# A two-layer cross-attention and expert kernel: the key stack in four 16-row transfers, its ones and the query zeros by DMA, a weight in 96 rows

## What was changed

The key parts go to memory with a row pitch of T + 32 elements, and the third part goes there twice, so that two neighbouring slabs of `k_parts` always hold the parts of two combinations. The stack is read in four transfers of 16 rows, in 2 KB pieces. The combinations are taken in another order; the set is the same. The ones of rows 64 to 66 are copied by SP from the tile `ones`, and the zeros of `qs` by SP from rows 96 to 127 of `ks`, two copies of 32 rows a batch. POOL keeps the first fill of `ks` alone. SP's waits for `e_Y` now stand ahead of the third expert's weights; the copies of a batch count into `qs_in[b]`. The second group weight is padded to 96 rows on the host and loaded in 96 rows.

```diff
--- before.py
+++ after.py
@@ -32,6 +32,7 @@
 EPS = 1e-5
 
 E0, K0, CAP0, I0 = 64, 6, 64, 88
+I0P = 96
 SI = 2 * I0
 GE = 8
 NG = E0 // GE
@@ -40,7 +41,8 @@
 
 NH, HD = 16, 8
 PARTS_Q = (0, 1, 2, 0, 1, 2, 0, 1)
-PARTS_K = (0, 0, 0, 1, 1, 1, 2, 2)
+PARTS_K = (0, 1, 0, 1, 0, 1, 2, 2)
+KEY_SLABS = (0, 0, 0, 2)
 NCOMB = len(PARTS_Q)
 KROWS = NCOMB * HD
 VW = HD + 1
@@ -75,6 +77,7 @@
 
 SCALE1 = 1.0 / float(HD) ** 0.5
 SLOTS = LAG + 64 + 64 + 2
+KPAD = 32
 
 E1, F1 = 8, 512
 RING1 = 3
@@ -227,7 +230,7 @@
         wT = biased[0:3 * E1, :, :].rearrange("p c e -> p (c e)")[:, 0:512].bitcast(BF16)
 
         xn_dram = nc.dram_tensor("normalised", [T, P], F32, kind="Internal").ap()
-        kscratch = nc.dram_tensor("k_parts", [3, P, T], BF16, kind="Internal").ap()
+        kscratch = nc.dram_tensor("k_parts", [4, P, T + KPAD], BF16, kind="Internal").ap()
         qscratch = nc.dram_tensor("q_parts", [NB, 3, P, TB], BF16, kind="Internal").ap()
 
 
@@ -331,7 +334,7 @@
                 es = slice(g * GE, (g + 1) * GE)
                 sp.dma_start(big[:, at:at + GE * SI].rearrange("p (e i) -> p e i", e=GE),
                              w13_in[:, es, :]).then_inc(ld_w0[g], 16)
-                sp.dma_start(big[0:I0, at + GE * SI:at + WCOLS].rearrange("p (e d) -> p e d", e=GE),
+                sp.dma_start(big[0:I0P, at + GE * SI:at + WCOLS].rearrange("p (e d) -> p e d", e=GE),
                              w2_in[:, es, :]).then_inc(ld_w0[g], 16)
 
             def expert_weights(e):
@@ -355,17 +358,26 @@
             sp.wait_ge(k1_hi, 2)
             sp.wait_ge(k1_mid, 2)
             sp.wait_ge(k1_lo, 2)
-            sp.dma_start(kscratch.rearrange("j p t -> p j t"), parts[:, :, :]).then_inc(kd_out, 16)
-            sp.wait_ge(kd_out, 16)
+            sp.dma_start(kscratch[0:3].rearrange("j p t -> p j t")[:, :, 0:T], parts[:, :, :]
+                         ).then_inc(kd_out, 16)
+            sp.dma_start(kscratch[3, :, 0:T], parts[:, 2, :]).then_inc(kd_out, 16)
+            sp.wait_ge(kd_out, 32)
 
             def keys_stacked(i):
-                sp.dma_start(ks[i * HD:(i + 1) * HD, :, :],
-                             kscratch[PARTS_K[i]].rearrange("(d h) t -> d h t", d=HD)
+
+                rows = kscratch[KEY_SLABS[i]:KEY_SLABS[i] + 2].rearrange(
+                    "j (d h) t -> (j d) h t", d=HD)
+                sp.dma_start(ks[2 * i * HD:2 * (i + 1) * HD, :, :], rows[:, :, 0:T]
                              ).then_inc(ks_in, 16)
 
             sp.wait_ge(xn_out, 32)
-            for i in range(NCOMB):
+            for i in range(NCOMB // 2):
                 keys_stacked(i)
+
+            sp.wait_ge(c_all, 2)
+            for i in range(3):
+                sp.dma_start(ks[KROWS + i:KROWS + i + 1, :, :].rearrange("p h t -> p (h t)"),
+                             ones[:, :]).then_inc(ks_in, 16)
 
             for g in range(RING0, NG):
 
@@ -375,6 +387,18 @@
             sp.wait_ge(sh_sb, 4)
             for e in range(2):
                 expert_weights(e)
+
+            def query_zeros(b):
+
+                n = NH * TB // 2
+                for i in range(2):
+                    sp.dma_start(big[KROWS + 32 * i:KROWS + 32 * (i + 1), b * n:(b + 1) * n],
+                                 ks[P - 32:P, :, :].rearrange("p h t -> p (h t)").bitcast(F32)[:, 0:n]
+                                 ).then_inc(qs_in[b], 16)
+
+            for done, b in ((NG - 2, 3), (NG - 1, 0), (NG, 1), (NG, 2)):
+                sp.wait_ge(e_Y, done)
+                query_zeros(b)
             sp.wait_ge(e_PTv, NG)
             sp.wait_ge(e_PTa, NG)
             expert_weights(2)
@@ -405,7 +429,6 @@
 
             queries_stacked(0)
             queries_stacked(1)
-            sp.wait_ge(c_all, 1 + NB)
             for k in range(2 * NB):
                 maxima_stacked(k)
                 if k < 2:
@@ -484,7 +507,8 @@
                 pool.tensor_copy(parts[:, 1, half(h2)], (ra, rb)[h2][:, :]).then_inc(k1_mid, 1)
 
             pool.wait_ge(k1_mid, 2)
-            chained(pool.memset(ks[KROWS:P, :, :].bitcast(F32), 0.0))
+            pool.memset(ks[KROWS:P, :, :].bitcast(F32), 0.0).then_inc(c_all, 1)
+            pool.wait_ge(c_all, 2)
             power(2)
             power(3)
             pool.wait_ge(ln_rstd, 4)
@@ -510,21 +534,6 @@
                         out=xg[:, g % 2, j, :], out_offset=None, in_=xn_dram,
                         in_offset=bass.IndirectOffsetOnAxis(
                             ap=slot_token[:, g % NS, j:j + 1], axis=0)).then_inc(e_xg[g], 16)
-            ones_pair = 0x3F803F80
-            chained(pool.memset(ks[KROWS:KROWS + 3, :, :].bitcast(I32), ones_pair))
-
-            def query_zeros(b):
-
-                n = NH * TB // 2
-                pool.memset(big[KROWS:P, b * n:(b + 1) * n], 0.0).then_inc(c_all, 1)
-
-
-            pool.wait_ge(e_Y, NG - 2)
-            query_zeros(3)
-            pool.wait_ge(e_Y, NG)
-            for b in range(3):
-                query_zeros(b)
-            pool.wait_ge(c_all, 1 + NB)
             for step in range(4, 8):
                 power(step)
 
@@ -694,7 +703,7 @@
                 a.wait_ge(q1_res, b + 1)
                 a.copy(parts[:, 1, batch(b)], query_rest(b)).then_inc(q1_mid, 1)
 
-            a.wait_ge(kd_out, 16)
+            a.wait_ge(kd_out, 32)
             a.wait_ge(z_T, 1)
             norm_transposed(4)
             a.wait_ge(z_T, 2)
@@ -1042,7 +1051,7 @@
                 if m >= 2:
                     pe.wait_ge(a_max, m - 1)
                 if m % NH == 0:
-                    pe.wait_ge(qs_in[b], 48)
+                    pe.wait_ge(qs_in[b], 32 + 48)
                 for j in range(2):
                     h = 2 * hp + j
                     ins = mm(bank[m % 2][:, j * KV:(j + 1) * KV], qs[:, b, h, chunk(i)],
@@ -1112,9 +1121,8 @@
                 pe.wait_ge(a_onT, c + 1)
                 mm(bank[NORMED_BANK[c]][:, 0:P], onT[:, chunk(c)], packa[:, A_WO1:A_WO1 + P]).then_inc(a_out, 1)
 
-            pe.wait_ge(c_all, 1 + NB)
             pe.wait_ge(v1_sb, 3)
-            pe.wait_ge(ks_in, 16 * NCOMB)
+            pe.wait_ge(ks_in, 16 * (NCOMB // 2 + 3))
 
             def router_logits(h2):
                 pe.wait_ge(ln_tsb, 8 + h2 + 1)
@@ -1707,7 +1715,7 @@
         "bo": a["L1_xattn_bo"][None],
         "ws2": a["L0_ffn_ws2"].T.reshape(2, I0, P).transpose(1, 0, 2),
         "w13": cat([a["L0_ffn_w1"], a["L0_ffn_w3"]], axis=1).transpose(2, 0, 1),
-        "w2": a["L0_ffn_w2"].transpose(2, 0, 1),
+        "w2": np.pad(a["L0_ffn_w2"].transpose(2, 0, 1), ((0, I0P - I0), (0, 0), (0, 0))),
         "ew1": a["L1_ffn_W1"].transpose(1, 0, 2),
         "ew2": a["L1_ffn_W2"].reshape(E1, NF, P, P).transpose(2, 0, 1, 3),
     }
```

## The program it belongs to

```python
x = x + L0_xattn(layernorm(x), ctx, ...)   # one head of width 128
x = x + L0_ffn(layernorm(x), ...)          # 64 experts, top 6, at most 64 tokens each, and a shared expert
x = x + L1_xattn(layernorm(x), ctx, ...)   # 16 heads of width 8
x = x + L1_ffn(layernorm(x), ...)          # 8 experts, top 2, capacity 160
```

## The kernel as it stood

| | |
|---|---|
| median of three runs | 363.67 us |
| profiled execution, its own time | 365.13 us |
| span of that execution (first to last instruction) | 363.1 us |
| mean granted TensorE clock | 0.888 |
| PE busy | 296.1 us (82% of the span) |
| DVE busy | 249.8 us (69%) |
| ACT busy | 190.4 us (52%) |
| POOL busy | 132.5 us (36%) |
| chain that ended last | PE 59%, DVE 17%, DMA 8%, ACT 6%, issue 5%, POOL 3% |

### Its profile

The page is one execution under the profiler, slowest core; times in us unless marked ns, Lnnn a source line. Parts: engine busy times, 40 slices in busy tenths (PEclk is TensorE's granted clock), DMA queues, the critical chain, the costliest instruction groups (busy, mean ns, idle before and its releaser), DMA issues.

```text
span 363.1 us, 5707 instructions
## 1 busy us (share of the span) xinstructions
PE 296.1 (82%) x2004; PEld 197.9 (55%) x2004; DVE 249.8 (69%) x578; ACT 190.4 (52%) x351; POOL 132.5 (36%) x148
## 2 busy tenths in 40 slices
PE   1996826149999984885479999999988999999995
PEld 0575422134887873672114455544565777777773
DVE  3566893329477558418497778764679888998876
ACT  1364211030445551423135767676886888888881
POOL 5972454617444485044224401110103633353100
PEclk9998876555899998899556999999999999999998
DMA  7913356523588791000604200030000111000001
GB/s 218 287 47 116 61 70 87 74 29 30 117 174 157 145 234 35 28 31 23 130 10 103 62 5 2 3 120 1 0 2 0 65 53 58 0 3 0 0 2 59
DMA packets 12377, 23.96 MB, mean 66 GB/s; under 512 B 2020, under 2 KB 7036, under 8 KB 12029
## 3 DMA queue, kind: packets, MB, share of 16 engines
q1 hardware_dynamic: 10043, 20.39, 21.6%
q0 software_dynamic: 1024, 2.10, 6.3%
q10 hardware_dynamic: 1282, 1.12, 1.1%
HBM read 20.88 MB, written 2.62 MB: 65 GB/s over the span
## 4 chain that ended last, share of the span: by engine, by line
PE 59%; DVE 17%; DMA 8%; ACT 6%; issue 5%; POOL 3%; ACTq 0%; SPq 0%; DVEq 0%; POOLq 0%
PE bank L773 55%; DMA xg<-normalised,slot_token 5%; DVE score L1604 2%; DVE splits L1421 2%; DMA packc<-in_packc 2%; DMA big<-q_parts 1%; DVE pbuf L1393 1%; PE bank L966 1%; POOL big L519 1%; DVE xn L1271 1%; POOL xg L509 1%; POOL rstd L460 1%; PE bank L1102 1%; ACT frbuf L763 1%; ACT pbuf L767 1%
## 5 line engine op out<-in xcount | busy, mean ns | idle before, releaser
L773 PE MATMUL bank<-frbuf,splits 128*128 128x512 f32 x384 | 95.8, 399 | 1.3 <-DVE frbuf L1650 0.9
L773 PEld LDWEIGHTS bank<-frbuf,splits 128*128 128x128 f32 x384 | 69.7, 188 | 21.5 <-issue 5.3
L1650 DVE TENSOR_TENSOR frbuf<-pbuf,frbuf 128x512 fp32r<-128x512 f32 x64 | 52.5, 830 | 12.0 <-ACT pbuf L767 11.5
L509 POOL DMA_INDIRECT xg<-normalised,slot_token x32 | 37.0, 1157 | 43.6 <-DVE slot_token L1413 18.3
L1604 DVE TENSOR_REDUCE score<-bank 128x2 f32<-128x512 f32 x64 | 42.1, 687 | 14.6 <-PE bank L773 13.9
L763 ACT ACTIVATE frbuf<-bank,biases 128x512 fp32r<-128x512 f32 x64 | 44.2, 691 | 13.2 <-PE bank L773 9.8
L739 ACT ACTIVATE pbuf<-bank 128x512 f32<-128x512 f32 x64 | 37.1, 598 | 15.9 <-PE bank L773 15.6
L767 ACT ACTIVATE pbuf<-bank,biases 128x512 f32<-128x512 f32 x64 | 43.7, 683 | 0.0
L773 PE MATMUL bank<-ks,big 128*128 128x256 bf16 x128 | 29.4, 322 | 6.6 <-DVE score L1604 3.7
L554 POOL CAST splits<-ew 128x512 fp32r<-128x512 f32 x16 | 13.1, 818 | 45.8 <-PE bank L773 45.8
L678 ACT COPY gT<-bank 88x512 f32<-88x512 f32 x8 | 4.7, 582 | 45.4 <-PE bank L966 45.4
(11 more groups left out here) (193 smaller groups left out, 510.9 us busy)
## 6 DMA issues: line engine op xcount, KB each, us to landing
big<-in_w SPq DMA_DIRECT2D x8, 704.0 KB
ew<-in_ew SPq DMA_DIRECT2D x16, 256.0 KB, 3.3
big<-in_w SPq DMA_DIRECT2D x8, 352.0 KB
ks<-k_parts SPq DMA_DIRECT2D x8, 256.0 KB
big<-q_parts SPq DMA_DIRECT2D x8, 192.0 KB
k_parts<-parts SPq DMA_DIRECT2D x1, 768.0 KB, 3.9
x<-in_x SPq DMA_DIRECT2D x2, 256.0 KB, 5.6
normalised<-xn ACTq DMA_DIRECT2D x2, 256.0 KB, 2.3
```

Of the source, the lines that this page charges most:

```text
L509: pool.indirect_dma_start(out=xg[:, g % 2, j, :], out_offset=None, in_=xn_dram, in_offset=bass.IndirectOffsetOnAxis(ap=slot_token[:, g % N ...
L773: return pe.matmul(out_, lhsT, rhs, start=start, stop=stop, skip_group_check=True)
L1650: v.tensor_tensor(out=actl[:, n % NA, :], in0=act[:, n % 4, :], in1=acth[:, n % NA, :].bitcast(F32), op=ALU.subtract).then_inc(f_lo, 1)
```

## Timing with the edit

Run time went down by 4.9%.

The changed kernel takes 346.91 us (median of ten runs, 342.67 to 348.33), and the kernel before, run beside it, 364.94 (360.0 to 368.57). The ratio is 0.9506 with a 95% interval of 0.9442 to 0.9569: faster by 18.0 us, where the sum had 18.3. Medians count every run; ratios and their intervals leave out those over 1.5% above their kernel's fastest, so the two can differ a little. The profiled execution took 347.16 us with a span of 345.2. A second execution, from the later run after_again, was profiled too (347.05 median, span 344.6).

The account below looks back on a forecast made before the run. PE was taken to bound the kernel, stalling at group 0's gather behind the key stack and at DVE comparisons held by POOL's fills. Savings 11.0 + 7.0 + 0.3 = 18.3 us gave 345.4 us, range 340 to 351.5.

Parts of the forecast that it names:

- the sum: Whole kernel: key stack 11.0, fills 7.0 and powers 0.3 add to 18.3 us saved, 345.4 us; chance 0.72.
- Key stack: Start of expert loop: faster stack ends before group 0's gathers, so group 2's slot numbers come 11.0 us sooner.
- the three things that the prediction named as making it wrong: Queue 1 full at 62 us, clock 0.50 beyond 85 us, or PE waiting much over 2.46 us for big<-q_parts.
- The ones: Three 32 KB rows copied behind the key stack, wanted only by the scores 130 us later: cost 0.
- rival 1: Stack still crosses group 0's gathers; each us of landing after 66.7 costs one, 4 at 71 (349.5 us); chance 0.08.
- Fills: Late expert loop: without POOL's fills at 131.55 and 138.53, DVE's line 1421 comparisons no longer stall; 7.0 us saved.
- Powers: Behind the expert loop: without the last three fills, POOL's powers (line 460) and DVE's line 1469 come 0.3 us sooner.
- the query zeros: Eight 256 KB copies on SP's queue ahead of the query parts; cost taken as 0, 6.4 us at 68 GB/s.
- rival 2: The zero copies come into the queries' way: 2 to 6.4 us lost, 347.5 to 352 us; chance 0.05.
- Rival 4: Early expert loop: PE's clock rises earlier, saving up to 4 us more, 341.5 to 344 us; chance 0.05.
- Rival 5: PE's clock stays low: 6.1 us more per group, three of seven groups eat the gain; chance 0.04.
- rival 3: Stack gets no faster, its rate set elsewhere, and the gather waits as before: only 7.3 us remain, 356.4; chance 0.06.

Follow-up runs that it names:

- after_again: The changed kernel itself run once more, beside other variants: 347.05 us, ratio 0.9556 to the kernel before.
- stack_only: The kernel before with only the key stack changed (four transfers of 16 rows, 2 KB pieces), POOL's fills kept: 353.72 us, ratio 0.9687.
- after: The changed kernel, in its first profiled execution: 347.16 us, span 345.2; median of its ten runs 346.91 us.
- fills_only: The changed kernel with the old key stack and 88 rows for the second weight, so only ones and zeros moved: 359.51 us, ratio 0.9753.
- ones_pool: The changed kernel with the ones filled by POOL again behind its last gather, zeros still by DMA: 351.29 us, ratio 0.9609.
- zeros_pool: The changed kernel with the query zeros filled by POOL again, ones still by DMA: 345.71 us, ratio 0.943.
- w2_88: The changed kernel with the second group weight in 88 rows again: 347.11 us, ratio 0.9509.
- one_piece: The changed kernel without the pitch padding, so each row is one 32 KB piece, still in 16-row transfers: 346.37 us, ratio 0.9546.
- rows8: The changed kernel with the stack again in eight 8-row transfers, but in 2 KB pieces: 351.29 us, ratio 0.9628.
- rows64: The changed kernel with eight slabs written and the stack read in one 64-row transfer: 345.81 us, ratio 0.9505.

## Afterwards

### Why the prediction was right, and where it was not

**The sum.** 18.3 predicted, 18.0 measured between the medians. The predicted 345.4 us is 1.5 below 346.91, and 1.3 of that is the base: the kernel before had 363.67 in the three runs shown and 364.94 here.

**Key stack, 11.0 us.** Its size came out where the gathers had nothing else in their way: 11.0 from group 1 to group 2 in stack_only. In the changed kernel it is 10.8 and 9.6, and that 10.5 and 11.1 stand at group 5 is in part luck: after began the loop 1.5 us late and won and lost time by the clock (below), after_again began it 1.0 early. One step under it failed: "I take a value nearer the slow end", the stack over by 58 us at 136 GB/s. It ran at 107 GB/s and ended at 62.6 in after and 61.4 in after_again, across the gathers' issue, and that is one of the three things that the prediction named as making it wrong: queue 1 was full to 62. A second came for a short time, the clock at 0.50 beyond 85 us (89.3 to 92.7 in after). The estimate from the Trainium skill, page "SBUF — State Buffer", section "Door 1: The DMA port swizzle (why `[64,N]` ≈ `[32,N]`)", was 104 GB/s and 62 us, and the trace agrees with it; so does the 197 GB/s of the 64 rows with the page's 196 for partitions 0 to 63. I had set it aside on the trace's 68 GB/s, where the page's 27 GB/s a port makes 54. That was the wrong use of the two: for eight rows the figure was a fifth under the 68, but the rule, that the rate goes with the partitions reached, held from 8 to 64 rows. The number of transfers changed along with the rows (eight, four, one), and the runs do not tell the two apart. The prediction's cause of the old wait, a gather's turn behind one 32 KB row after another, holds in part only: with 2 KB pieces in eight rows 8.15 us of it stay.

**The ones, 0 us.** This is the second mis-sized term. "0, or the part of rival 1 if their small pieces were slow": they go out behind the stack while group 0 is being gathered, and hold PE's wait at 3.50 us where it is 0.85 without them. On the time that is 1.5 by the slot numbers, counted from those of group 1 (5.42 against 3.95), and 1.2 by the medians.

**Why the total held all the same.** The argument that DVE's one-hot sets the next step was right, and it absorbs most of a late gather. In after, the one-hot ended at 66.82 + 2.29 = 69.11, 1.5 us later than in the trace of before, as that execution was behind from the start of the loop, and PE's next step came at 69.37: the late gather cost 0.3. In after_again the one-hot ended at 66.62 and the step came at 68.08: 1.5. Rival 1 thus came true in part, at 0.3 to 1.5 us instead of its 4.

**Fills, 7.0 us.** Right in place, mechanism and size: groups 5 and 6 moved by 7.0 us against each other in both traces (10.5 to 17.5, 11.1 to 18.0), and by 6.9 in fills_only. That the ones and not the zeros are the cause was not told apart in the prediction; ones_pool and zeros_pool show it. The row on which it rests is DVE's 7.30 us beside the fill of 6.93: the fill began 1.49 us ahead, and the first of the three comparisons took 5.99 us, to about half a us behind the fill's end. The same page of the Trainium skill, section "Who interferes with whom", has POOL share a pair of ports with DVE's two-port modes, which `tensor_scalar` can enter; whoever issues first holds the pair for a whole instruction. ones_pool agrees; in zeros_pool the comparisons and the fill did not meet, and took 2.08 and 1.80 us.

**Powers, 0.3 us, and the query zeros.** The slow start behind the old stall was worth 0.4 between groups 6 and 7 (8.57 us before, 8.21 after), which I had left out. SP issues the query parts at 151.74 instead of 169.88, 18.14 sooner, so 0.3 more than group 7 moved. This is the predicted 0.3, and zeros_pool and after differ by the same (7.66 and 7.34 us). The transfer of the query parts takes it back, in the chain of waits of after:

```profile
81.59 7.17 DMA xg<-normalised,slot_token
...
154.76 5.12 DMA big<-q_parts
```

It took 4.76 before: 0.36 us more, with PE's wait at 2.73 against 2.46. The zeros are not the cause: in zeros_pool, without them on the queue, it takes 5.18 with a wait of 2.67, and in w2_88 and one_piece, with them, 4.90 and 4.65. So rival 2 did not occur, and the 0.36 is scatter from run to run.

**The clock (rivals 4 and 5).** Rival 4 came true in some executions. Three of the ten runs took 342.67 to 344.09 us at a mean clock of 0.925 to 0.931, against 346.35 to 348.33 at 0.903 to 0.912 in the other seven; the forecast for this rival was 341.5 to 344. The profiled execution, at 0.916, shows how it can be lost again: its clock rose at 72.2 and it was 12.8 us ahead at line 975 of group 0 (77.75 for 90.55), but then PE came to group 2 before its gather. The last of these gathers was issued at 81.59 and landed 7.17 us later (first row of the chain above), beside group 3's weights, which SP had issued at 80.15; that these held it up was not shown. PE waited 2.13, the clock fell for 3.4 us, and 10.5 was left. In one_piece the clock rose at 71.8 with no wait for group 2, and the profiled execution took 342.35: there POOL was through with the issue of these gathers at 79.37, where in after it was at 82.53, and the slot numbers of group 1 came 2.3 us sooner (62.84). Why the clock rises early in one execution and not in the next stays open. Rival 5 did not occur, and rival 3 is excluded by rows8 and rows64: the stack's rate follows its rows.

### What to carry to other kernels

Read what a late producer costs against the next one in line: here a gather could be up to 3.5 us late and cost 1.5, and a much faster stack gave only 1.4 until DVE's order was changed too. Give a transfer as many destination partitions as it can have, and send small stragglers such as rows of constants where nothing on the path is being fetched. Before moving two neighbouring fills to another engine, ask which of them starts ahead of the instruction that it holds up; only that one needs to move.

### What the runs showed of the hardware

- The stack's rate went with the number of rows of one transfer: 60 to 70 GB/s at 8 (42 to 62 us in rows8 and before), 107 at 16, 197 at 64. The number of transfers went down with it. With 16 rows it was the same in 2 KB and in 32 KB pieces.
- While 16-row transfers kept all 16 engines full, the gathers of the other queue hardly moved. Group 0's four gathers are 128 packets; issued from 56.1, 54.3 and 55.3 us on, they had 1, 29 and 23 packets begun by 62 (after, after_again, and one_piece with its 32 KB pieces), and all 128 in rows64. The first of them ended at 62.7, 61.3 and 61.8, as the stack did (62.6, 61.4, 61.9). With eight rows, which take half of the engines' time, smaller pieces did help (8.15 us of wait for 13.06).
- Three rows of 32 KB, 96 KB in all and in 256-byte pieces, held gather 0 by 2.65 us (3.50 against 0.85), though 96 KB are 0.9 us at the stack's own 107 GB/s.
- With the same program, the clock's low stretch at the start of the loop ended at 72.2 us in one execution and at 82.7 in another. Of the ten runs of the changed kernel, the three at a mean clock of 0.925 to 0.931 were some 4 us faster than the others.
